# A gated transformer layer on eight cores: inverse of the softmax sums by block transposes and a reciprocal on DVE

### What does this kernel compute?

```python
xn = layernorm(x)                                  # 2048 x 1024 a core
q, k, v = rope(xn @ Wq), rope(xn @ Wk), xn @ Wv    # 16 heads of 64
attn = softmax(causal(q @ k.T / 8))
s = (attn @ v) @ Wo
h = layernorm(xn) * gamma + beta
z = silu(h @ dequant(fc1) + b1) @ dequant(fc2) + b2
out = x + s * silu(xn + 0.5 * z)
```

### What was edited?

ACT's Ln and Exp of the sums (128 x 512) are taken out. In their place DVE does three operations just ahead of the product, at the product's place in its order: a transpose of the sums by blocks of 32 x 32 out of PSUM, a reciprocal of the first column of each of the 16 blocks, and a transpose of that column, read 32 times, back into the old layout. All 64 rows of a head hold the same sums, so one column a block has them all. TensorE's waits on Ln become waits on the first transpose. There is one buffer of the inverse in place of two.

```diff
+    rinv = const("rinv", 16, F32, 4)
...
-    linv = [at(f"linv{i}", 512, F32, RG + 2048 * i) for i in range(2)]
+    sums_t = at("sums_t", 512, F32, RG)
+    linv = at("linv", 512, F32, RG + 2048)
...
-            def inverse_sums(s):
-
-                m, qg, c = steps[s]
-                if c < 2 * qg + 1:
-                    return
-                g = 4 * m + qg
-                if g >= 2:
-                    w.wait_ge(s_o, g - 1)
-                w.at(e.activation(linv[g % 2][:], ps[2][:, 512:1024], AF.Ln), s_val, s + 1).then_inc(s_lns, 1)
-                w.at(e.activation(linv[g % 2][:], linv[g % 2][:], AF.Exp, scale=-1.0), s_lns, g + 1).then_inc(s_li, 1)
-
             for s in range(-1, ns):
                 if s >= 0:
                     probs(s, 0)
-                    if steps[s][2] == 0 and s > 0:
-                        inverse_sums(s - 1)
                     probs(s, 1)
...
-            inverse_sums(ns - 1)
...
-                w.at(e.tensor_mul(o_fm[:, S * m + 512 * qg:S * m + 512 * (qg + 1)], ps[2][:, 0:512], linv[g % 2][:]),
+                w.at(e.transpose(sums_t[:], ps[2][:, 512:1024]), s_val, s + 1).then_inc(s_turn, 1)
+                w.at(e.reciprocal(rinv[:], fap(sums_t, [[32, 16]])), s_turn, g + 1).then_inc(s_rinv, 1)
+                w.at(e.transpose(linv[:], fap(rinv, [[1, 16], [0, 32]])), s_rinv, g + 1).then_inc(s_li, 1)
+                w.at(e.tensor_mul(o_fm[:, S * m + 512 * qg:S * m + 512 * (qg + 1)], ps[2][:, 0:512], linv[:]),
                      s_li, g + 1).then_inc(s_o, 1)
...
-                            w.wait_ge((s_o, s_lns)[what], g)
+                            w.wait_ge((s_o, s_turn)[what], g)
...
-                w.wait_ge(s_lns, 32)
+                w.wait_ge(s_turn, 32)
```

More of the change, by code:

```diff
@@ L383, in build_nc @@
         s_run, s_bprod, s_bln, s_bexp, s_stb, s_g2p, s_g2e = (sem(n) for n in ("s_run", "s_bprod", "s_bln", "s_bexp", "s_stb", "s_g2p", "s_g2e"))
-        s_sc, s_exp, s_mask, s_val, s_lns, s_li, s_o = (sem(n) for n in ("s_sc", "s_exp", "s_mask", "s_val", "s_lns", "s_li", "s_o"))
+        s_sc, s_exp, s_mask, s_val, s_turn, s_rinv, s_li, s_o = (sem(n) for n in ("s_sc", "s_exp", "s_mask", "s_val", "s_turn", "s_rinv", "s_li", "s_o"))
         s_dq, s_hg, s_h, s_fc1, s_silu = (sem(n) for n in ("s_dq", "s_hg", "s_h", "s_fc1", "s_silu"))
```

### What did one profiled run look like?

How to read it: one execution, slowest core, us unless ns; L and a number is a source line. 1 busy time by engine, 2 the same in 40 slices (tenths; PEclk the granted TensorE clock), 3 DMA queues, 4 the chain that set the end, 5 groups by cost and what they waited for, 6 DMA issues and landing times.

```text
span 1007.3 us, 15460 instructions; the slowest of 8 cores (996.7 to 1007.3 us)
## 1 busy us (share of the span) xinstructions
PE 930.5 (92%) x6430; PEld 430.5 (43%) x6430; DVE 425.3 (42%) x709; ACT 492.1 (49%) x637; POOL 78.4 (8%) x162
## 2 busy tenths in 40 slices
PE   1688979999999999987799999999999999999997
PEld 1464334444544445332244444444444444444443
DVE  3675647575746676556511111000033333333433
ACT  4853768888888888867843433434300010000000
POOL 1431201010100110311000000000000000000000
PEclk9999999999999999998999999999999999999999
DMA  9853968657656858752089999763563414333210
GB/s 230 217 108 65 276 183 267 213 165 230 200 177 200 228 150 248 193 167 85 1 219 284 282 297 291 165 151 106 154 256 136 144 66 157 136 91 118 72 51 35
DMA packets 89622, 171.65 MB, mean 170 GB/s; under 512 B 8416, under 2 KB 45424, under 8 KB 88432
## 3 DMA queue, kind: packets, MB, share of 16 engines
q1 hardware_dynamic: 76768, 152.23, 49.2%
q0 software_dynamic: 12784, 18.43, 9.8%
HBM read 132.41 MB, written 37.76 MB: 169 GB/s over the span
## 4 chain that ended last, share of the span: by engine, by line
PE 75%; ACT 8%; DVE 7%; DMA 6%; issue 3%; POOL 1%; SPq 0%; DVEq 0%; POOLq 0%
PE ps L1182 22%; PE ps L1219 22%; PE ps L1151 9%; PE ps L1024 6%; PE ps L1198 6%; PE ps L1130 5%; PE ps L982 5%; DMA swp<-raw 5%; ACT pb L643 4%; DMA xbuf<-x 2%; DVE raw L769 1%; ACT linv L656 1%; ACT linv L655 1%; ACT xnb L604 1%; POOL swp L529 1%
## 5 line engine op out<-in xcount | busy, mean ns | idle before, releaser
L643 ACT ACTIVATE pb<-ps,negub 128x1024 bf16<-128x1024 f32 (+1 forms) x320 | 298.3, 982 | 76.9 <-PE ps L1130 74.7
L1182 PE MATMUL ps<-xn,w1t 128*128 128x512 bf16 x1024 | 221.2, 379 | 0.0
L677 ACT ACTIVATE yst<-ps,b 128x512 bf16<-128x512 f32 x128 | 88.0, 687 | 131.3 <-PE ps L1182 131.3
L1182 PEld LDWEIGHTS ps<-xn,w1t 128*128 128x128 bf16 x1024 | 100.2, 98 | 120.7
L683 ACT ACTIVATE tf<-tf 128x512 f32<-128x512 f32 x32 | 20.2, 630 | 257.8 <-DVE tf L951 257.8
L1024 PE MATMUL ps<-xn,wqk 128*64 128x512 bf16 x896 | 119.7, 385 | 1.2 <-DVE run L813 0.8
L1219 PE MATMUL ps<-w2a,ybuf 128*128 128x512 bf16 x512 | 115.7, 379 | 0.0
L1219 PE MATMUL ps<-w2b,ybuf 128*128 128x512 bf16 x500 | 113.1, 379 | 0.0
L1130 PE MATMUL ps<-qk,qk 64*128 64x512 bf16 (+3 forms) x640 | 98.7, 359 | 14.2 <-ACT pb L643 13.6
L1151 PE MATMUL ps<-pb,v_tm 128*64 128x512 bf16 (+3 forms) x640 | 91.4, 363 | 11.2 <-DVE o_fm L899 6.1
L1151 PE MATMUL ps<-pb,ones 128*64 128x512 bf16 (+3 forms) x640 | 89.0, 358 | 0.0
(11 more groups left out here) (99 smaller groups left out, 644.5 us busy)
## 6 DMA issues: line engine op xcount, KB each, us to landing
dqi<-fc_q SPq DMA_DIRECT2D x64, 512.0 KB, 6.5
dqs<-fc_scales SPq DMA_DIRECT2D x64, 512.0 KB, 8.2
y_spill<-yst SPq DMA_DIRECT2D x32, 512.0 KB, 6.7
ybuf<-y_spill SPq DMA_DIRECT2D x7, 2048.0 KB, 9.6
w_deq<-dqo SPq DMA_DIRECT2D x48, 256.0 KB, 4.0
xbuf<-x SPq DMA_DIRECT2D x16, 512.0 KB, 7.1
w1t<-w_deq SPq DMA_DIRECT2D x32, 256.0 KB, 7.0
xt<-x SPq DMA_DIRECT2D x16, 512.0 KB, 4.5
```

The source lines that it names most:

```text
L643: w.at(e.activation(fap(pbuf[n_done % 6], [[512, 2], [1, n]], offset=off), fap(ps[i], [[512, 2], [1, n]], offset=off), AF.Exp, bias=bias, ...
L677: w.at(e.activation(yst[f % 3][:, 512 * tg:512 * (tg + 1)], ring[n % 4], AF.Silu, bias=b1[:, f:f + 1]), s_fc1, n + 1).then_inc(s_silu, 1)
L1182: last = e.matmul(ring[n % 4], w1t[f % 4][:, 128 * fc:128 * (fc + 1)], xn[:, S * fc + 512 * tg:S * fc + 512 * (tg + 1)], start=(fc == 0), ...
```

### How long did it take before?

| what | before |
|---|---|
| time, median of 3 runs | 1009.87 us |
| the profiled execution, span of its slowest core | 1007.3 us (cores 996.7 to 1007.3) |
| PE busy | 930.5 us (92%) |
| ACT busy | 492.1 us (49%) |
| DVE busy | 425.3 us (42%) |
| chain that ended last | PE 75%, ACT 8%, DVE 7%, DMA 6%, issue 3% |
| granted TensorE clock, mean, of the two dies | 0.993 and 0.990 |

### What happened to the run time?

New time over old: 1.0442, so slower.

With the change the kernel takes 1055.84 us (median of 4 runs, 1052.79 to 1058.34) against 1009.68 us before (4 runs beside them, 1006.28 to 1012.56): 1.0442 times the time of before, 95% interval 1.0400 to 1.0484. It is slower, as forecast, but by 46 us in place of 14 us, and outside the range. Some executions of these kernels come out slower than the rest, with a lower granted clock on the cores of one die, and every ratio here leaves them out.

What follows compares the result with a forecast made beforehand. TensorE was taken to set the pace in the attention; 24 us of stalls at 32 groups, less perhaps 10 us given back, made +14 us: 1024 us, range 1004 to 1040 us.

Steps and rivals of the forecast that it cites:

- TensorE sets the pace there, and DVE's place matters more than its room: Attention steps, 300 to 350 us: TensorE busy 48.1 of 50 us, DVE 31.2; DVE has room, but the place is bad.
- The chain grows by 1.45 us (0.65 + 0.15 + 0.65): Ahead of the product on DVE: each transpose 0.65 us, the reciprocal 0.15 us, about 1.45 us a group, 46 us in all.
- The mean wait is 0.75 us a change, 24 us over 32: Next group's first value matmul: slack 0.15 and 1.27 us against 1.45 us more, stalls 1.3 and 0.2 us; 32 groups cost 24 us.
- Score waits that vanish give back 10 us: Score matmuls wait 13.0 us for probabilities; vanished waits and earlier masks where ACT is freed give back perhaps 10 us.
- DVE has the room on average: In the attention DVE, busy 31.2 of 50 us, was said to have room on average for about 46 us more.

### Why the direction was right and the size wrong

The main cause: at each of the 32 group changes TensorE can't go on until DVE has written the product of values and inverse, and the change put a transpose, a reciprocal and another transpose in front of that product in DVE's order. In the profiled execution TensorE's waits for the product grew from 6.1 to 50.9 us. With these three operations behind the product instead (same load, result not used) the attention took 416.8 us in place of 454.2; with them one step earlier the kernel took 1019.6 us in place of 1055.84; before the change it was 1009.68.

Taken one change at a time, the runs divide the attention's 46.7 us into three steps: ACT's relief alone, with no inverse at all, -8.9 us; the three operations added behind the product, +18.1 us; the same operations moved ahead of it, +37.4 us. The sum is 46.6 us. Another order of steps would divide it otherwise; that the chain stands ahead of the product is the largest step here.

The traces divide it by what TensorE did (mean of 8 cores): waits for the product +44.6 us (6.1 to 50.7), waits for probabilities -9.2 us (14.2 to 5.0), other waits about -1 us, and TensorE's own busy time +12.4 us (376.7 to 389.1). The forecast had 24 us of waits for the product, 10 us given back, and nothing for the last term: +14 us. So the step that failed is the price of the waits, 24 us forecast and 44.6 measured, and beside it a term left out, 12.4 us of slower matmuls.

- *TensorE sets the pace there, and DVE's place matters more than its room*: held. DVE was busy 31.2 of 50 us before, and still the place of one chain a group made a difference of 37.4 us.
- *The chain grows by 1.45 us (0.65 + 0.15 + 0.65)*: too small. The rows after have it:

```profile
L888 DVE STREAM_TRANSPOSE linv<-rinv 128x512 f32<-128x512 f32 x30 | 21.3, 711 | 1.0
...
L886 DVE STREAM_TRANSPOSE sums_t<-ps 128x512 f32<-128x512 f32 x30 | 21.2, 705 | 0.0
...
L887 DVE RECIPROCAL rinv<-sums_t 128x16 f32<-128x16 f32 x30 | 7.6, 254 | 1.0
```

  0.71 + 0.25 + 0.71 us, and some 0.03 to 0.04 us between each and the next: 1.79 us more from first start to the product's end. The Trainium skill, "Vector Engine (DVE) Microarchitecture Reference", section 3.8, says that DVE's transpose sustains one element per cycle per lane. No run here counts cycles; the trace agrees in so far as a transpose of 128x512 takes 0.71 us, hardly more than the product of the same shape (0.69 us).

- *The mean wait is 0.75 us a change, 24 us over 32*: this is the step that failed most. It came from two group changes with slack of 0.15 and 1.27 us. In those figures a matmul that starts 0.15 us behind the product counted as slack, and it is none: it is the time that TensorE takes to start behind a product it waits for. Every one of the 31 value matmuls of the changed kernel's profiled core starts 0.14 to 0.15 us behind its product. Less that, the slack of all 31 changes of before has a mean of 0.47 us and is at most 1.4 us, less than the 1.79 us that were added. So TensorE had to wait at every change, 1.79 - 0.47 = 1.32 us longer on average. Measured is 1.44 us more (50.7 less 6.1 us, by 31); TensorE also came to the product earlier, since ACT was freed.
- *Score waits that vanish give back 10 us*: they did vanish (14.2 to 5.0 us as means of 8 cores), and without any inverse that was worth 8.9 us. But with ACT freed TensorE arrives earlier at the product and waits longer for it. With ACT's work put back into the changed kernel, waits for probabilities rose by 6.0 us and waits for the product fell by 5.6 us on the profiled cores, and the idle time of the attention, 65.2 us as a mean of 8 cores, stayed as it was: under the waits for the product the relief took nothing off the idle time.
- *Left out: load*. "DVE has the room on average" isn't the same as free. Behind the product, where TensorE doesn't wait for them, the three operations still cost 18.1 us against the run without them. Some 9.5 us of this are longer waits for masked probabilities (4.9 to 14.4 us, means of 8 cores), since masks stand behind the three operations in one order. In the changed kernel those waits did not grow (5.0 to 5.2 us), so the 18.1 us are the price of that other order and not a part of the loss that its trace shows. An estimate agrees: the run without any inverse has 8.8 us of waits for the product and a mean slack of 0.33 us, so 1.79 us more at 31 changes make 8.8 + 31 x 1.46 = 54 us, and 50.7 us were measured. The longer chain alone is enough for the waits.
- *Left out: the clock*. Behind long waits the granted clock fell to 0.50, so the first matmuls after such a wait ran at half speed. On all eight cores it fell at the same six group changes, among others: those that ended at 152, 211, 232, 323, 380 and 495 us on the profiled core after waits of 1.9 to 3.9 us; before, it never fell between 142 and 420 us, on any core. In the attention it stood at 0.50 for 40.1 us in place of 11.9 us (means of 8 cores); at half speed, 28 us more of that lose up to 14 us by estimate, and TensorE's busy time grew by 12.4 us. The Trainium skill, "TensorE: Matmul & The Clock Gate", Part 1, has the clock at one of two levels, set by how busy TensorE has been; the trace agrees on the two levels, with stretches of 0.50 and of 1.00. The fall goes with the waits: with the operations behind the product the clock stood at 0.50 for 20.5 us of the attention, and for 40.1 us with them ahead.

The trace of before held most of the size already: the slack of all 31 group changes, in place of two, gives 31 x 1.32 = 41 us of waits. Not tried: the product itself moved forward with the inverse, or the work in another idle stretch of DVE; how much of the 18 us of load a better order could hide is open. One step earlier, the kernel was still 1.1% slower than before; there DVE itself stood idle for 14.4 us in front of the first transpose, until the sums were done.

### What carries over to other kernels?

Before moving work to an engine that has room, find out who waits for the operation it will stand in front of, and measure the slack of that hand-over at every occurrence, without the fixed start-up time of the hand-over itself. A chain longer than the greatest slack shows up at every occurrence. And if the moved work's input is ready early, as the sums here were, 2.5 us on average before DVE came to them, give it a place of its own in the order, not that of its consumer; here one step earlier brought back 34.1 of 46.7 us. Check that the input really is ready there at every occurrence, since an engine that works in a fixed order stands idle where it is not.

### What did the runs show of the hardware?

- A float32 block transpose on DVE of 128x512 took 0.705 us out of PSUM in the changed kernel, 0.700 us out of SBUF (median, with the three operations behind the product), and 0.711 us out of SBUF with a source of 16 columns each read 32 times: the source and the repeated read made a difference of some 0.01 us.
- A reciprocal of 128x16 took 0.254 us, more than a third of a transpose with 32 times as many elements; a copy of 128x1 out of PSUM took 0.155 us in the kernel before.
- A TensorE matmul that waited for a DVE product started 0.14 to 0.15 us behind its end, at all 31 group changes of the changed kernel's profiled core.
- A wait of TensorE of 2.84 us was followed by a stretch at a granted clock of 0.50, in which four score matmuls took 1.04 us where they take 0.60 us at 1.00. Not each such wait was: on the profiled core waits of 2.1 us at 268 and 286 us, and of 2.4 us at 333 us, passed at full clock.
